# Banded attention stage: two query tiles' weights turned by one DMA, one set of query slots, the stage's last loads spread over several units

### Which function is being tuned?

```python
x = x + attn_a(layernorm(x))      # causal attention, 16 heads, low-rank keys and values
x = x + ffn(layernorm(x))         # 1024 -> 256 -> 4096 -> gelu -> 256 -> 1024
x = x + attn_b(layernorm(x))      # banded attention, below
x = x + ffn(layernorm(x))         # the same weights again

# attn_b
q = (x @ q_w.T + q_b).reshape(B, S, 16, 64).transpose(0, 2, 1, 3)   # k, v likewise
scores = jnp.einsum('bhqd,bhkd->bhqk', q, k) / scale
masked = (col > row) | (row - col >= 256)
attn = jax.nn.softmax(jnp.where(masked, -jnp.inf, scores), axis=-1)
out = jnp.einsum('bhqk,bhkd->bhqd', attn, v)
return out @ o_w.T + o_b
```

### What was edited?

Exponentials, turned weights and the DMA that turns them now go by pairs of query tiles (J = m // 2): three `pq` slots and four `PT` slots of 1536 columns instead of three and six of 768, one DMA per pair instead of two. LAGT is 6 instead of 4. The projected queries have one set of slots instead of two, which makes the room. The load of `ow` is issued in four parts at units M-42, M-38, M-34 and M-30; the attention output in two parts at M-24 and M-22; the four tiles of residual rows one by one at M-21, M-19, M-17 and M-15, each with its own semaphore, and the bias is added four units after each. The rest of the diff moves buffers.

```diff
-LAGT = 4
+LAGT = 6
-        pq = [keep("pq%d" % i, 768, BF16) for i in range(2)]
+        pq = [keep("pq0", 1536, BF16)]
...
+        def place(m):
+
+            return (m // 2 % 3, m // 2 % 4, 2 * span(m - 1)[2] * 128 if m % 2 else 0)
...
-            def turn_weights(m):
-
-                q, k0, nb = span(m)
-                e.wait_ge(sem["wex_sb"], 2 * m + 2)
-                if m >= 6:
-                    e.wait_ge(sem["wpv_ps"], m - 5)
-                e.dma_start_transpose(out=PT[m % 6][:, 0:nb * 256].rearrange("p (k j) -> p k j", k=2 * nb),
-                                      in_=pq[m % 3][:, 0:nb * 256]).then_inc(sem["pt_ld%d" % (m % 6)], 16)
+            def turn_weights(J):
+
+                nb = 2 * (span(2 * J)[2] + span(2 * J + 1)[2])
+                e.wait_ge(sem["wex_sb"], 4 * J + 4)
+                if J >= 4:
+                    e.wait_ge(sem["wpv_ps"], 2 * J - 6)
+                e.dma_start_transpose(out=PT[J % 4][:, 0:nb * 128].rearrange("p (k j) -> p k j", k=nb),
+                                      in_=pq[J % 3][:, 0:nb * 128]).then_inc(sem["pt_ld%d" % (J % 4)], 16)
...
-            for m in range(M + 14):
+            for m in range(M + LAGT + 10):
                 n, t = divmod(m, 4)
-                if m < M:
-                    turn_weights(m)
+                if m < M and m % 2:
+                    turn_weights(m // 2)
...
-                                       qw_[c % 2][hs, p * 512 + t * 128:p * 512 + t * 128 + 128],
+                                       qc[hs, p * 512 + t * 128:p * 512 + t * 128 + 128],
...
-                e.wait_ge(*pt_done(m))
+                e.wait_ge(*pt_done(H))
+                x, y, at = place(m)
...
-                                       PT[m % 6][:, (h * nb + j) * 128:(h * nb + j) * 128 + 128],
+                                       PT[y][:, at + (h * nb + j) * 128:at + (h * nb + j) * 128 + 128],
...
+                    if c:
+                        e.wait_ge(sem["s_ps"], 8 * (n - 7))
+                    e.activation(out=qc[:, i * 512:i * 512 + 512], in_=bank(b),
                                  func=AF.Identity, bias=qbr[:, i:i + 1]).then_inc(sem["qw_sb"], 1)
...
-                if h == 0 and m >= 3:
-                    e.wait_ge(*pt_done(m - 3))
-                e.activation(out=pq[m % 3][:, h * w:h * w + w], in_=bank(m % 2 * 2 + h, 0, w), func=AF.Exp,
+                x, y, at = place(m)
+                if h == 0 and m % 2 == 0 and m >= 6:
+                    e.wait_ge(*pt_done(m // 2 - 3))
+                e.activation(out=pq[x][:, at + h * w:at + h * w + w], in_=bank(m % 2 * 2 + h, 0, w), func=AF.Exp,
...
-                if m == M - 40:
+                if m in (M - 42, M - 38, M - 34, M - 30):
+                    i = (m - M + 42) // 4
                     e.wait_ge(sem["vw_ps"], 8 * NC)
-                    weights("ow", "w_ow")
-                if m == M - 24:
+                    e.dma_start(out=W["ow"][:, i * 2048:i * 2048 + 2048], in_=DT["ow"][:, i * 2048:i * 2048 + 2048]
+                                ).then_inc(sem["w_ow"], 16)
+                if m in (M - 24, M - 22):
+                    i = (m - M + 24) // 2
...
-                    e.dma_start(out=att[2][:].rearrange("p (r j) -> p r j", r=8),
-                                in_=aD2[:, :, 0:512].rearrange("r p j -> p r j")).then_inc(sem["att_ld2"], 16)
-                    for i in range(4):
-                        e.dma_start(out=xr[12 + i][:], in_=x2v[i]).then_inc(sem["xr_ld3"], 16)
-                if m in (M - 18, M - 16, M - 14, M - 12):
-                    i = (m - M + 18) // 2
-                    e.wait_ge(sem["xr_ld3"], 64)
+                    e.dma_start(out=att[2][:, i * 2048:i * 2048 + 2048].rearrange("p (r j) -> p r j", r=4),
+                                in_=aD2[i * 4:i * 4 + 4, :, 0:512].rearrange("r p j -> p r j")).then_inc(sem["att_ld2"], 16)
+                if m in (M - 21, M - 19, M - 17, M - 15):
+                    i = (m - M + 21) // 2
+                    e.dma_start(out=xr[12 + i][:], in_=x2v[i]).then_inc(sem["xf_ld%d" % i], 16)
+                if m in (M - 17, M - 15, M - 13, M - 11):
+                    i = (m - M + 17) // 2
+                    e.wait_ge(sem["xf_ld%d" % i], 16)
                     e.tensor_tensor(out=xr[12 + i][:], in0=xr[12 + i][:], in1=obb[:], op=ALU.add
                                     ).then_inc(sem["ob_sb"], 1)
```

More of the change, by code:

```diff
@@ L290, in build @@
         xc = [put("xc%d" % i, D, F32) for i in range(2)]
-        qw_ = [put("qc0", 4096, BF16)]
+        qc = put("qc", 4096, BF16)
         KR = [put("KR0", 6 * 1280, BF16)]
@@ L294, in build @@
         put, _ = lay(base + 32768)
-        qw_.append(put("qc1", 4096, BF16))
+        pq += [put("pq%d" % i, 1536, BF16) for i in (1, 2)]
+        PT3 = put("PT3", 1536, BF16)
         VR3 = put("VR3", 2 * 1040, BF16)
         atq = [put("atq%d" % i, 512, BF16) for i in range(2)]
-        atf.append(put("atf1", 512, BF16))
         assert _[0] <= base + 49152, _
@@ L303, in build @@
         vbb = put("vb_s", D, BF16)
-        pq.append(put("pq2", 768, BF16))
-        PT5 = put("PT5", 768, BF16)
+        PT2 = put("PT2", 1536, BF16)
         at32_1 = put("at32_1", 256, F32)
@@ L311, in build @@
         VR.append(put("VR4", 2 * 1040, BF16))
-        PT = [put("PT%d" % i, 768, BF16) for i in range(5)] + [PT5]
+        PT = [put("PT%d" % i, 1536, BF16) for i in range(2)] + [PT2, PT3]
+        atf.append(put("atf1", 512, BF16))
         at32 = [put("at32_0", 256, F32), at32_1]
@@ L341, in build @@
         sems("sc_ps", "ex_sb", "pt_rdy", "pv_ps", "acc_sb", "ln_sb", "rec_sb", "atn_sb", "atn_st0", "atn_st1")
-        sems("att_ld0", "att_ld1", "att_ld2", "xr_ld0", "xr_ld1", "xr_ld2", "xr_ld3",
+        sems("att_ld0", "att_ld1", "att_ld2", "xr_ld0", "xr_ld1", "xr_ld2", "xf_ld0", "xf_ld1", "xf_ld2", "xf_ld3",
              "xr_st0", "xr_st1", "xr_st2", "xr_st3", "b2x_sb",
@@ L348, in build @@
         sems("bias_ld", "vb_ld", "xc_ld0", "xc_ld1", "xp_ld0", "xp_ld1", "vone_set", "kw_ps", "vw_ps", "qw_ps", "kw_sb", "vw_sb", "qw_sb",
-             "s_ps", "tt_sb", "wex_sb", "pt_ld0", "pt_ld1", "pt_ld2", "pt_ld3", "pt_ld4", "pt_ld5", "wpv_ps",
+             "s_ps", "tt_sb", "wex_sb", "pt_ld0", "pt_ld1", "pt_ld2", "pt_ld3", "wpv_ps",
              "wrec_sb", "at32_sb", "atq_sb", "at_ld0", "at_ld1", "watn_st0", "watn_st1")
@@ L409, in turn_done, with pt_done @@
             return sem["xnT_m%d" % (L % 4)], 16 * ((L - nt) // 4 + 1)
-        def pt_done(m):
-            return sem["pt_ld%d" % (m % 6)], 16 * (m // 6 + 1)
+        def pt_done(J):
+            return sem["pt_ld%d" % (J % 4)], 16 * (J // 4 + 1)
         def span(m):
@@ L772, in ffn_unit @@
                             e.wait_ge(sem["w_ow" if k else "w_wo"], 16 * 4)
-                        e.wait_ge(sem["att_ld%d" % a], 16 * (len(uses(aset, k, c)) + 1))
+                        e.wait_ge(sem["att_ld%d" % a], 32 if k and c == 0 else 16 * (len(uses(aset, k, c)) + 1))
                     take(b)
@@ L1056, in evacuate @@
                     e.wait_ge(sem["qw_ps"], n + 1)
-                    e.activation(out=qw_[c % 2][:, i * 512:i * 512 + 512], in_=bank(b),
+                    if c:
+                        e.wait_ge(sem["s_ps"], 8 * (n - 7))
+                    e.activation(out=qc[:, i * 512:i * 512 + 512], in_=bank(b),
                                  func=AF.Identity, bias=qbr[:, i:i + 1]).then_inc(sem["qw_sb"], 1)
```

### What did one profiled run look like?

The page is one execution under the profiler, slowest core; times in us unless marked ns, Lnnn a source line. Parts: engine busy times, 40 slices in busy tenths (PEclk is TensorE's granted clock), DMA queues, the critical chain, the costliest instruction groups (busy, mean ns, idle before and its releaser), DMA issues.

```text
span 2821.6 us, 49765 instructions; the slowest of 8 cores (2804.4 to 2821.6 us)
## 1 busy us (share of the span) xinstructions
PE 2491.1 (88%) x13040; PEld 1096.2 (39%) x13040; DVE 1658.0 (59%) x4025; ACT 1962.3 (70%) x2708; POOL 731.0 (26%) x720
## 2 busy tenths in 40 slices
PE   5879898888989898888989999998888877599998
PEld 3433343333433343333334444444434433244443
DVE  6756676667666776665535454466666656345443
ACT  3579999999989999999744545466666654254545
POOL 3320111111011101121132222144444413354441
PEclk9999999999999999999999999999999987799999
DMA  9310000000000000027055535669999887633532
GB/s 228 95 25 5 10 7 9 7 6 11 5 10 7 9 6 10 7 41 168 10 107 144 150 112 139 171 126 166 163 160 167 156 140 149 155 98 109 161 109 87
DMA packets 405819, 242.80 MB, mean 86 GB/s; under 512 B 342320, under 2 KB 374960, under 8 KB 405424
## 3 DMA queue, kind: packets, MB, share of 16 engines
q1 hardware_dynamic: 395488, 203.95, 30.7%
q0 software_dynamic: 10064, 35.66, 6.7%
HBM read 124.97 MB, written 50.33 MB: 62 GB/s over the span
## 4 chain that ended last, share of the span: by engine, by line
PE 60%; ACT 13%; SPq 9%; DMA 6%; issue 6%; DVE 5%; POOL 1%; ACTq 0%; DVEq 0%; POOLq 0%
PE psum L720 12%; PE psum L757 11%; ACT pt L971 10%; PE psum L807 8%; PE psum L797 8%; PE psum L776 8%; SPq L572 5%; DMA PT<-pq 4%; PE psum L786 2%; PE psum L863 2%; PE psum L819 2%; PE psum L670 2%; DVE accs L1191 2%; PE psum L858 2%; SPq L579 1%
## 5 line engine op out<-in xcount | busy, mean ns | idle before, releaser
L971 ACT ACTIVATE pt<-psum 128x1024 bf16<-128x1024 f32 (+3 forms) x1152 | 1041.6, 950 | 76.3 <-PE psum L720 63.5
L720 PE MATMUL psum<-QB,KB 128*128 128x512 bf16 (+3 forms) x2304 | 648.4, 363 | 89.2 <-ACT pt L971 78.6
L757 PE MATMUL psum<-pt,VB 128*128 128x512 bf16 (+3 forms) x2304 | 647.4, 363 | 63.3 <-DVE accs L1191 45.9
L1176 DVE TENSOR_SCALAR pt<-pt 128x1024 bf16<-128x1024 bf16 x896 | 421.4, 482 | 356.2 <-ACT pt L971 354.0
L1000 ACT ACTIVATE hid<-psum,b_s 128x512 bf16<-128x512 f32 x512 | 351.3, 687 | 358.2 <-PE psum L797 350.1
L1365 POOL TENSOR_TENSOR atn<-accs,lnd 64x512 bf16<-64x512 f32 x128 | 165.6, 1294 | 1073.4 <-ACT lnd L984 1049.6
L1068 ACT ACTIVATE pq<-psum,nmx 128x384 bf16<-128x384 f32 (+2 forms) x512 | 261.8, 571 | 225.4 <-DMA PT<-pq 152.2
L1268 DVE CUSTOM_DVE_ANT_0 psum<-psum,swab_s 128x384 f32<-128x384 f32 (+2 forms) x512 | 270.3, 569 | 200.4 <-PE psum L884 185.2
L720 PEld LDWEIGHTS psum<-QB,KB 128*128 128x128 bf16 x2304 | 183.3, 97 | 425.2 <-issue 348.9
L757 PEld LDWEIGHTS psum<-pt,VB 128*128 128x128 bf16 x2304 | 216.7, 98 | 312.3 <-issue 113.5
L797 PE MATMUL psum<-pl,W_v 128*128 128x512 bf16 x1024 | 305.3, 380 | 2.2 <-DVE at L1282 1.3
(11 more groups left out here) (107 smaller groups left out, 2943.6 us busy)
## 6 DMA issues: line engine op xcount, KB each, us to landing
xa<-x SPq DMA_DIRECT2D x32, 512.0 KB, 8.6
xr<-x SPq DMA_DIRECT2D x32, 512.0 KB, 10.5
x2D<-xr SPq DMA_DIRECT2D x32, 512.0 KB, 3.1
out<-xr SPq DMA_DIRECT2D x32, 512.0 KB, 3.0
att<-aD SPq DMA_DIRECT2D x15, 1024.0 KB, 9.1
xr<-x2D SPq DMA_DIRECT2D x28, 512.0 KB, 8.0
xc<-x2D POOLq DMA_DIRECT2D x24, 512.0 KB, 5.2
aD<-atn SPq DMA_DIRECT2D x64, 128.0 KB, 1.8
```

The lines of the kernel that those rows point to most:

```text
L720: ins = e.matmul(bank((g % 2) * 2 + h, o, 512), KB[s][h][:, u * 128:u * 128 + 128], QB[s][h][:, c * 512 + o:c * 512 + 512], start=True, st ...
L757: ins = e.matmul(bank(4 + h, o, 512), VB[p // 2 % 2][:, vo + h * 64:vo + h * 64 + 128], pt[(g - LAG) % 6][:, h * 512 + o:h * 512 + 512], s ...
L971: e.activation(out=pt[g % 6][:].rearrange("p (h j) -> p h j", h=2)[:, :, o:512], in_=psum[:, (g % 2) * 1024:(g % 2) * 1024 + 1024] .rearra ...
L1176: e.tensor_scalar(out=pg, in0=pg, scalar1=P_HI, scalar2=P_LO, op0=ALU.min, op1=ALU.max).then_inc(sem["pt_rdy"], 1)
```

### What were the times without the change?

| | us |
|---|---|
| median of 3 runs (2826.18 to 2829.14) | 2828.75 |
| the profiled execution's own time | 2823.17 |
| its span, slowest core (core 5) | 2821.6 |
| the other cores' spans | 2804.4 to 2816.3 |

### What was expected?

It took TensorE as the banded stage's pace, interrupted by the turning of weights, with DMA engine work limiting the gain. Terms 15 + 10 + 12 - 2 = 35 us gave 2794 us, range 2770 to 2818.

### Faster or slower?

Change in run time: -2.5%.

| | us |
|---|---|
| before, median | 2829.14 |
| after, median | 2760.57 |
| ratio after to before | 0.9753, 95% interval 0.9733 to 0.9773 |
| forecast | 2794 (2770 to 2818) |
| spans by core before | 2804.4 to 2821.6 |

The kernel is about 69 us faster, twice the 35 us of the forecast. All of the gain lies in the banded stage. The table times stretches of it by the start of the exponentials of query tiles 0, 208, 232 and 255, as the trace has them, medians of the eight cores.

What follows compares the result with a forecast made beforehand.

Steps and rivals of the forecast that it cites:

- Direction: Whole kernel, through the banded stage: faster, 2794 us; chance of faster 0.88, within 0.2% 0.06, slower 0.06.
- 15 us out of 51 in the first stretch: Banded stage up to 2300 us: pairing turns frees SyncE's queue; 15 of TensorE's 51 idle us return, DMA work remaining.
- The slots and the lag: Banded stage: three two-tile slots let ScalarE run four tiles ahead; LAGT 6 gives a pair one tile's former slack.
- one set of slots for the queries costs nothing: Query slots in the banded stage: one set costs 0 us, since the scores it waits for are pairs behind.
- The load of ow, 10 us: Late banded stage: loading ow stopped TensorE for 11.07 us; four parts and a deeper buffer give back about 10.
- The last 24 tiles, 12 us: Last 79 us of the banded stage, with att and xr loads and a queue full of turns: 12 of 38 return.
- The drain, 2 us back: End of the banded stage: the last pair lands later at the drain, which costs 2 us.
- The strongest counter-case: Banded stage: double-size turns land in over 6 us, hold values() 0.2 us per pair; 2850 us, chance of slower 0.06.

### Why was the prediction wrong in size?

**Direction, right.** The forecast was faster, 2794 us, because two turns of exponentials in one DMA free SyncE's queue. It was faster, but by 69 us: 2760.57 us against 2829.14, below the range of 2770 to 2818.

**The main cause** of the gain is that half as many turning DMAs (a turn transposes exponentials for TensorE) stand in SyncE's queue, which had set the pace. Before, ScalarE waited 115.5 us in 83 places for turns to land, and the queue stood full: turns of 1.19 to 1.22 us end to end with gaps of 0.13 us, and over the first 208 query tiles (451 us) only 17 us in gaps over 0.3 us. When each pair's turn was again issued as two DMAs, one of a single block and one of the rest, with all buffers, waits and blocks as in the changed kernel, the kernel took 2850.7 us, and the first 208 query tiles 468 us instead of 392. When every tile had its own turn, in the deep buffers, with the long lag and the spread loads, it took 1.0025 of the time before. A single issue more per pair costs more than all of the gain.

**The step that failed: 15 us out of 51 in the first stretch.** The prediction counted 51 us in which TensorE was idle up to 2300 us and took back only 15, since the DMA engines, at a share of 0.86 with the same blocks to move, would leave no more. The first 208 tiles became 59 us shorter by the median of the cores (451.0 to 391.9), 52 us on the slowest. The DMA share rose to 1.01, the rate from 155 to 175 GB/s, and TensorE was busy 398 of 400 us on the fastest core. The share of 0.86 belonged to a stretch that something else paced; the queue fed the DMA engines too slowly. The prediction had the right arithmetic in its hands, 1.2 us freed per pair, and set against it a limit that no row showed. The trace before allowed a check: four turns of 1.34 us (gaps included), an output turn of 1.3 and a store of 0.66 are 7.3 us per four tiles, and the turns of xn, 24 of 1.36 us in 208 tiles, add 0.6. That is 7.9 us of the queue against 7.7 us of TensorE's busy time (402 us in 208 tiles, slowest core), so the queue is over.

The 51 us of idle time were no upper bound either. On the fastest core TensorE's busy time for the same 208 tiles fell from 398 to 382 us, while its idle time fell from 47 to 2 us; the granted clock read 0.99 and 1.00. How much of the shorter busy time is the clock was not separated. On the slowest core TensorE was still idle for up to 21 of 400 us.

**The slots and the lag, right.** Three pair slots and a lag of six tiles were to give the turn of a pair the time to land. It landed after 4.6 us at the median, before 3.2, and they cover that. They are part of the gain: the changed kernel took 2785 us with only two slots, and 2804 us with the lag back at four. That one set of slots for the queries costs nothing was not tried alone; ScalarE, which writes them, waited only once before doing so, 0.9 us, from 1836 to 2235 us.

**The load of ow, 10 us: the amount came, the reason was wrong.** Tiles 208 to 232 became 9.5 us shorter. The prediction took the 11 us for which TensorE had stopped behind this load as time to win by spreading it. But with the loads put back into bursts, and the rest changed, the stage from first to last tile took the same time (510.7 and 511.1 us): tiles 208 to 232 took 53.6 us, so 5.2 of the 9.5 us came without spreading, and the other 4.3 were lost again in the last 24 tiles (66.1 us with bursts, 69.9 spread). And in the kernel before, spreading alone shortened the stop of 11 us to at most 3.2 us and changed nothing in the time (ratio 1.0007). What spreading gives to the changed kernel is the difference of two ratios, 0.9786 and 0.9753, whose intervals overlap.

**The last 24 tiles, 12 us: missed.** Of 38 idle us there, where the attention output and the residual rows are loaded, 12 were to come back. The tiles took 70.5 us before and 69.9 after, at a granted clock of 0.69 and 0.71 on the slowest cores. Here the queue has gaps after the change, and stops of 1 to 4 us behind the same loads, waits of ScalarE for VectorE and 6.3 us for the turned xn remain (6.9 before). Which of these sets the pace was not tried.

**The drain, 2 us back: right by the medians.** The last pair was to land later and cost 2 us. From the first exponential of the last tile to the end it is 398.2 us before and 400.4 after by the median of the cores, and 398.1 with only the lag back at four, so it goes with the lag. On the slowest cores, which give the time, it is 398.9 and 399.2.

**The strongest counter-case did not occur.** It had turns of twice the size landing in over 6 us and holding TensorE at each pair. With the changed slots and lag, TensorE waited for turns 25.9 us in 12 places over the whole stage, 46.8 in 24 before.

### What carries over to other kernels?

Add up how long the issuing queue is held per round of the loop, at the issue times in the trace, before reading any share of the DMA engines: a queue that is full end to end is a bound of its own, and DMAs whose hold does not grow with their size want to be merged, up to the point where the ring behind them covers the later landing. A busy share below 1 of an engine that does the same work afterwards sets no floor under a gain unless the trace shows who waits for that engine. The length of a stop is not its price: stops of 11 us, cut to 4 us and less, gave nothing while the queue set the pace. And undo the parts of a bundled change one at a time: here depth and lag are worth 25 and 44 us (2785 and 2804 against 2760), yet nothing without the merge.

Moving half of the turns to a second queue looks like another way. The Trainium skill, page "DMA: Bandwidth & Descriptors", section "DMA Transpose (X-bar)", says that two streams that both transpose can corrupt each other's data when in flight together, so that the later has to wait for the earlier. No run here shows that; merging the turns in one queue avoids the question.

### What did the runs show of the hardware?

- A turning DMA held SyncE's queue for 1.17 us with 4 blocks of 128x128, 1.20 with 6, 1.22 with 8, and 1.43 with 12, all medians; a single block issued apart took 1.13 us, the shortest 1.12. So at the median the hold is nearly all fixed, and one block in twelve, issued apart, cost 76 us over 208 tiles (468 against 392).
- The hold is not always at its median. With 12 blocks and the DMA engines at a share of 1.01, about a quarter of the turns held the queue for over 1.6 us, up to 6.26 us, and the average was 1.75 us. Why these take longer was not tried.
- The share of the DMA engines reads 1.01 over 400 us, and on the fastest core TensorE ran beside it at 398 of 400 us. The same blocks read 0.86 when the queue paced them and 0.79 when it paced them harder.
- A late turn shows up at whoever meets it first. With a shallow ring it was ScalarE (115.5 us); with a deep ring and again one turn per tile it was GpSimd (210.4 us for the output's turn) and, through it, VectorE's division (36.0 us in 16 places), at the same total time. In the changed kernel GpSimd waits for the output's turn too, 113.8 us in the first 400 us, and no division waits behind it.
